# Storing gathered fields one chunk further ahead of the layer-0 loads

## The chip, the cores and the metric

The kernel runs on one core of a Trainium2 chip. The metric is the device time of one execution in microseconds (us). PE is TensorE, DVE VectorE, ACT ScalarE, POOL GpSimd and SP SyncE, which here does nothing but issue DMAs.

## What is computed

A recommendation tower: 40 embedding rows of 32 floats are gathered for each of 512 samples, two compressed-interaction layers combine them, and three dense layers follow. In short:

```python
e = jnp.stack([tbl_f[ids[:, f]] for f in range(40)], axis=1)      # 512 x 40 x 32
h0 = relu(einsum('bid,bjd,ijs->bsd', x, x, W0) + b0)              # layer 0, x = e, 128 outputs
next_hidden, direct0 = h0[:, :64, :], h0[:, 64:, :]
direct1 = relu(einsum('bid,bjd,ijs->bsd', x, next_hidden, W1) + b1)   # layer 1
z = sum(concatenate([direct0, direct1], axis=1), axis=-1)         # 512 x 192
h = concatenate([z, dense_ctx]); h = relu(h @ W_top1 + b_top1); h = relu(h @ W_top2 + b_top2)
y = h @ W_top3
```

## The kernel before

The 512 samples are cut into 32 chunks of 16 samples, so that a chunk has 16 x 32 = 512 columns. The work of one chunk is a *period* of seven steps (the table `PERIOD`): five steps of layer 1 for chunk c and two of layer 0 for chunk c + 3 (`LEAD = 3`). Two periods, an even and an odd chunk, make one loop body; `q` is 0 or 1 for the two buffers of almost everything.

How a step works: ACT copies a slice of `x1` or `s0` to PSUM (`copy_x`, L293). DVE multiplies it with `h1` (layer 1) or `r0` (layer 0) into product tiles `z` or `zv` (`multiply`, L367). A product tile is contracted by PE in one of two ways. A plain unit (kind "N") is an fp32 matmul (L442). A split unit (kinds "P" and "V") is rounded by ACT to `zh` (`round_high`, L310), the remainder `zl` is made by POOL (`low_by_pool`, L398) or DVE (L373), and PE then does three fp32r matmuls (L447, L448, L449). A period has, in units of two tiles, four plain and six split ones of layer 1, and one and a half plain and two split ones of layer 0.

How the data of a chunk travels, and what each letter of this document means:

- gather: POOL copies the chunk's indices (`take_indices`, L406, which waits until the rows buffer of the same parity has been stored) and issues five indirect DMAs (`fetch_rows`, L410) between its other work.
- SF: SP stores the gathered rows to the DRAM scratch `fields` (`store_fields`, two DMAs, L458 and L460).
- L0: SP loads `s0` and `r0` from `fields` (`load_layer0`, six DMAs, L474 and L479), after a wait for that chunk's SF (the semaphore `stored`, L469) and for the multiplication that last read these buffers.
- X: SP loads `x1` (`load_x1`, L488).
- SH: SP stores layer 0's hidden half `hd` to the scratch `hidden` (`store_hidden`, L494), after a wait for ACT's `hd` (L318).
- H: SP loads `h1` (`load_hidden`, L502), after waits for SH of that chunk and for the multiplication that last read this buffer.

Each engine's program is an order written by hand; semaphores alone tie them together. SP's order in the period of chunk c is X(c+1), H(c+1), SF(c+4), SH(c+2), L0(c+4). POOL gathers chunk c + 5 in the period of chunk c. Five chunks are gathered ahead of the loop.

Of the kernel before, what the change touches and what calls it, by code (L numbers as in the profile page):

```python
# [53 lines left out]
GATHER_AT = [0, 1, 2, 3, 4]  # L54
# [7 lines left out]
def body_steps(it):  # L62
    if not isinstance(it, int):
        return list(range(BODY))
    return [k for k in range(BODY) if (it >= 0 if step_of(k)["layer"] == 1 else
                                       0 <= 2 * it + k // STEPS + LEAD < CHUNKS)]


def units_of(it, k):
    if isinstance(it, int) and it < 0:  # L70
        return [("N", 0, step_of(k)["products"][0][2])]
    return step_of(k)["units"]
# [34 lines left out]
def count(what, it, key):  # L107

    place = events(what, it).index(key) + 1
    if isinstance(it, int):  # L110
        return sum(len(events(what, other)) for other in range(FIRST, it)) + place
    return len(events(what, 1)) * it + (len(events(what, -2)) + len(events(what, -1)) + place)
# [49 lines left out]
def build(nc, idx_in, base_in, table, w0a_in, w0b_in, w1_in, b0_in, b1_in,  # L162
# [10 lines left out]
    with ctx:  # L173
# [67 lines left out]
        def need(eng, s, value):  # L241
            if not isinstance(value, int) or value > 0:
                eng.wait_ge(s, value)

        def is_int(it):
            return isinstance(it, int)
# [16 lines left out]
        def exists(it, c):  # L263

            return not is_int(it) or 0 <= 2 * it + c < CHUNKS
# [5 lines left out]
        def half(it, c):  # L271

            return it + c // 2, c % 2

        def scratch(rows_in, it, q, per):
            return rows_in[bass.ds((it * 2 + q) * per, per), :]
# [124 lines left out]
        def take_indices(cit, q):  # L401
            pool = nc.gpsimd

            need(pool, stored[q], 32 * cit)
            col = (cit * 2 + q) * GATHERS
            pool.tensor_copy(idx_slot[:, q, :], idx[:, bass.ds(col, GATHERS)]).then_inc(idx_copied, 1)  # L406
            pool.wait_ge(idx_copied, 2 * cit + (q + 1))

        def fetch_rows(q, g):
            nc.gpsimd.indirect_dma_start(rows[:, q, g * D:(g + 1) * D], None, table,  # L410
                                         bass.IndirectOffsetOnAxis(ap=idx_slot[:, q, g:g + 1].bitcast(u32), axis=0),
                                         ).then_inc(gathered[q], 16)
# [41 lines left out]
        def store_fields(cit, q):  # L454
            sp = nc.sync
            chunk = scratch(fields, cit, q, EXT).rearrange("f (b d) -> (f b) d", d=D)
            sp.wait_ge(gathered[q], 16 * GATHERS * (cit + 1))
            sp.dma_start(chunk[0:F * CB, :].rearrange("(g p) d -> p g d", p=128),  # L458
                         rows[:, q, :].rearrange("p (g d) -> p g d", d=D)).then_inc(stored[q], 16)
            sp.dma_start(chunk[F * CB:EXT * CB, :].rearrange("(g p) d -> p g d", p=128),  # L460
                         rows[:, q, 0:WRAP * CB // 128 * D].rearrange("p (g d) -> p g d", d=D)).then_inc(stored[q], 16)

        def load_layer0(cit, q):
            sp = nc.sync
            if not is_int(cit) or cit > 0:

                bit, c = half(cit, q - 2 - LEAD)
                sp.wait_ge(mul_done, count("product", bit, (c * STEPS + 6, "S")))
            sp.wait_ge(stored[q], 32 * (cit + 1))  # L469
            chunk = scratch(fields, cit, q, EXT)  # L470
            for s in range(2):
                for first, n in PARTS0:
                    at = chunk[4 - 4 * s + first:4 - 4 * s + first + n, :]
                    sp.dma_start(s0[first * BLOCKS:(first + n) * BLOCKS, q, s * COLS:(s + 1) * COLS],  # L474
                                 at.unsqueeze(1).broadcast_to([n, BLOCKS, COLS])).then_inc(s0_loaded[q], 16)
            for first, n in PARTS0:
                windows = bass.AP(tensor=chunk.tensor, offset=chunk.offset + (4 + first) * COLS,
                                  ap=[[COLS, n], [STRIDE * COLS, BLOCKS], [1, 4 * COLS]])
                sp.dma_start(r0[first * BLOCKS:(first + n) * BLOCKS, q, :, :].rearrange("p r n -> p (r n)"),  # L479
                             windows).then_inc(r0_loaded[q], 16)  # L480
# [10 lines left out]
        def store_hidden(cit, q):  # L491
            sp = nc.sync
            sp.wait_ge(hd_done, 2 * cit + (q + 1))
            sp.dma_start(scratch(hidden, cit, q, HALF), hd[0:HALF, q, :]).then_inc(h_stored[q], 16)  # L494
# [54 lines left out]
        def pool_body(it):  # L549
            for k in body_steps(it):  # L550
                c, r = divmod(k, STEPS)
                if r == GATHER_AT[0] and exists(it, c + 5):
                    take_indices(*half(it, c + 5))
                if any(m == "P" for m, _, _ in units_of(it, k)):
                    low_by_pool(it, k)
                if exists(it, c + 5):
                    for g, at in enumerate(GATHER_AT):
                        if at == r:
                            fetch_rows((c + 5) % 2, g)

        def tensor_body(it):
            for k in body_steps(it):
# [2 lines left out]
        def sync_body(it):  # L565
            for c in range(2):
                if exists(it, c + 1):
                    load_x1(*half(it, c + 1))
                    load_hidden(*half(it, c + 1))
                if exists(it, c + 4):  # L570
                    store_fields(*half(it, c + 4))
                if exists(it, c + 2):
                    store_hidden(*half(it, c + 2))
                if exists(it, c + 4):
                    load_layer0(*half(it, c + 4))

        block = ctx.enter_context(nc.Block())

        @block.sync
        def _(sp):  # L580
            sp.dma_start(idx_raw[:, :], idx_in).then_inc(idx_loaded, 16)
            sp.dma_start(idx_base[:, :], base_in).then_inc(idx_loaded, 16)
            sp.dma_start(b0[:, :], b0_in).then_inc(bias_loaded, 16)
            sp.dma_start(b1[:, :], b1_in).then_inc(bias_loaded, 16)
            store_fields(0, 0)
            load_layer0(0, 0)
            store_fields(0, 1)
            load_layer0(0, 1)
            store_fields(1, 0)
            store_hidden(0, 0)  # L590
            load_layer0(1, 0)
            load_x1(0, 0)
            load_hidden(0, 0)
            store_fields(1, 1)
            store_hidden(0, 1)
            load_layer0(1, 1)
            sp.wait_ge(feat_clear, 1)
            sp.dma_start(feat[0:DENSE, 0, :], dense_in).then_inc(top_loaded, 16)
            sp.dma_start(wt1[0:DENSE, 0, :], wt1_in[S1 + HALF:S1 + HALF + DENSE, :]).then_inc(top_loaded, 16)
            sp.dma_start(wt1[HALF:128, 0, :], wt1_in[0:HALF, :]).then_inc(top_loaded, 16)  # L600
            sp.dma_start(wt1[:, 1, :], wt1_in[HALF:HALF + S1, :]).then_inc(top_loaded, 16)
            sp.dma_start(wt2[:, :, :], wt2_in.rearrange("(t p) n -> p t n", p=128)).then_inc(top_loaded, 16)
            sp.dma_start(wt3[:, :], wt3_in).then_inc(top_loaded, 16)
            sp.dma_start(bt1[:, :], bt1_in).then_inc(top_loaded, 16)
            sp.dma_start(bt2[:, :], bt2_in).then_inc(top_loaded, 16)
            for it in range(BODIES):
                sync_body(it)
            sp.wait_ge(top_act, N1 // 128 + N2 // 128 + 1)
            sp.dma_start(out, y[:, :]).then_inc(y_stored, 16)
            sp.wait_ge(y_stored, 16)  # L610

        @block.gpsimd
        def _(pool):
            pool.wait_ge(idx_loaded, 32)
            pool.tensor_tensor(idx[:, :], idx_raw[:, :], idx_base[:, :], ALU.add).then_inc(idx_ready, 1)
            pool.wait_ge(idx_ready, 1)
            for cit, q in ((0, 0), (0, 1), (1, 0), (1, 1), (2, 0)):
                take_indices(cit, q)
                for g in range(GATHERS):
                    fetch_rows(q, g)  # L620
            pool_body(0)
            with pool.Fori(1, BODIES - 3) as it:
                pool_body(it)
            pool_body(BODIES - 3)
            pool_body(BODIES - 2)
            pool_body(BODIES - 1)
# [151 lines left out]
```

## Time and profile before

| what | value |
|---|---|
| median of 3 runs | 797.99 us (797.93 to 801.31) |
| the profiled execution | 799.06 us |
| its span, from the first to the last instruction | 797.2 us |
| PE, DVE, POOL, ACT busy | 90%, 76%, 76%, 52% |
| DMA | 137.21 MB, mean 172 GB/s |
| granted TensorE clock, mean | 0.986 of 2.4 GHz |

The busy time of PE is modelled from pipelined matmuls, so two neighbouring matmuls overlap in the rows; the distance between starts is the better measure. A wait on several semaphores is shown under one of them. SP and POOL rows with "DMA" are issues: what they move runs on afterwards in the DMA engines.

### The profile page before, as it was taken

What the parts mean: (1) busy time and instruction counts of PE and PEld (TensorE: products, weight loads), DVE (VectorE), ACT (ScalarE), POOL (GpSimd) and SP (SyncE); (2) the same over time, 40 slices, a digit from 0 to 9 for tenths busy, and PEclk for the clock granted to TensorE, in tenths of its full rate; (3) what the DMA queues carried; (4) which work ended last, traced back from release to release, by engine and by line L of the source; (5) the groups of instructions that cost most, each with busy time, mean ns of one, the idle gap of its engine ahead of it and who ended that gap; (6) DMA issues with size and microseconds to landing.
All of it is one profiled execution on the core that took longest, in us unless ns stands there. A gap on an engine that the chain in (4) does not pass through costs nothing.

```text
span 797.2 us, 8424 instructions
## 1 busy us (share of the span) xinstructions
PE 717.8 (90%) x2276; PEld 419.3 (53%) x2276; DVE 606.5 (76%) x421; ACT 415.7 (52%) x548; POOL 603.3 (76%) x383
## 2 busy tenths in 40 slices
PE   0468899999999999999999999999999999999998
PEld 0124455655555555555555555555555555565564
DVE  1248578798878788977888889877878799787970
ACT  0214455555555556556555565556555565565542
POOL 5526678978888798888988888888878978666650
PEclk9979899999999999999999999999999999999999
DMA  5688778887888889877878888888878998789500
GB/s 134 168 199 179 177 171 189 193 189 176 182 178 187 168 187 200 187 170 182 184 185 171 188 202 195 180 180 177 188 168 192 189 200 181 182 174 214 119 0 1
DMA packets 66909, 137.21 MB, mean 172 GB/s; under 512 B 41215, under 2 KB 44543, under 8 KB 54735
## 3 DMA queue, kind: packets, MB, share of 16 engines
q1 hardware_dynamic: 61360, 132.25, 74.8%
q0 software_dynamic: 5120, 2.63, 1.9%
q10 hardware_dynamic: 414, 2.17, 0.9%
q8 instruction: 6, 0.10, 0.0%
q14 instruction: 9, 0.07, 0.0%
HBM read 128.63 MB, written 8.39 MB: 172 GB/s over the span
## 4 chain that ended last, share of the span: by engine, by line
DMA 65%; SPq 21%; PE 7%; issue 3%; DVE 2%; POOL 1%; ACT 0%; DVEq 0%; ACTq 0%
DMA fields<-rows 59%; SPq L474 10%; SPq L479 5%; DMA h<-hidden 4%; PE acc L442 3%; SPq L458 2%; SPq L488 2%; SPq L502 2%; DVE z L367 1%; PE acc L723 1%; PE acc L447 1%; DMA r<-fields 1%; PE acc L448 1%; PE acc L449 1%; DMA idx_base<-idx_base_dram 1%
## 5 line engine op out<-in xcount | busy, mean ns | idle before, releaser
L398 POOL TENSOR_TENSOR zl<-z,zh 128x1024 fp32r<-128x1024 f32 x186 | 442.7, 2389 | 111.0 <-ACT zh L310 109.9
L367 DVE TENSOR_TENSOR z<-xr,h 128x2048 f32<-128x2048 f32 (+1 forms) x160 | 297.0, 1858 | 125.7 <-DMA h<-hidden 92.7
L442 PE MATMUL acc<-z,raw 128*128 128x512 f32 (+1 forms) x728 | 352.1, 605 | 41.6 <-DVE z L367 41.5
L310 ACT ACTIVATE zh<-z 128x1024 fp32r<-128x1024 f32 x186 | 196.5, 1056 | 247.4 <-DVE z L367 241.0
L447 PE MATMUL acc<-zh,w1h 128*128 128x512 f32 x384 | 194.7, 507 | 32.3 <-POOL zl L398 32.0
L442 PEld LDWEIGHTS acc<-z,raw 128*128 128x128 f32 (+1 forms) x728 | 139.8, 193 | 150.2 <-issue 132.1
L410 POOL DMA_INDIRECT rows<-table_dram,idx_slot x160 | 155.4, 971 | 31.9 <-issue 22.0
L448 PE MATMUL acc<-zh,w1l 128*128 128x512 f32 x384 | 151.9, 396 | 0.0
L449 PE MATMUL acc<-zl,w1h 128*128 128x512 f32 x384 | 151.5, 395 | 0.0
L367 DVE TENSOR_TENSOR z<-xr,r 120x2048 f32<-120x2048 f32 x64 | 126.2, 2014 | 31.4 <-DMA r<-fields 31.4
L447 PEld LDWEIGHTS acc<-zh,w1h 128*128 128x128 f32 x384 | 72.0, 188 | 119.0 <-POOL zl L398 84.1
L293 ACT ACTIVATE xr<-x 128x512 f32<-128x512 f32 x160 | 94.0, 588 | 14.7 <-DMA x<-fields 14.7
L310 ACT ACTIVATE zh<-zv 128x1024 fp32r<-128x1024 f32 x64 | 65.0, 1016 | 57.4 <-DVE zv L367 56.5
L448 PEld LDWEIGHTS acc<-zh,w1l 128*128 128x128 f32 x384 | 72.5, 189 | 26.7 <-issue 15.7
L449 PEld LDWEIGHTS acc<-zl,w1h 128*128 128x128 f32 x384 | 72.2, 188 | 17.4
L367 DVE TENSOR_TENSOR zv<-xr,h 128x1024 f32<-128x1024 f32 x64 | 78.5, 1227 | 1.1
L373 DVE TENSOR_TENSOR zl<-zv,zh 128x1024 fp32r<-128x1024 f32 x64 | 77.6, 1213 | 0.1
L447 PE MATMUL acc<-zh,w0h 120*128 120x512 f32 x116 | 53.9, 465 | 2.6 <-POOL zl L398 2.5
L293 ACT ACTIVATE xr<-s 120x512 f32<-120x512 f32 x64 | 37.2, 584 | 28.0 <-DMA s<-fields 28.0
L449 PE MATMUL acc<-zl,w0h 120*128 120x512 f32 x116 | 46.3, 399 | 0.0
L448 PE MATMUL acc<-zh,w0l 120*128 120x512 f32 x116 | 46.2, 398 | 0.0
L447 PEld LDWEIGHTS acc<-zh,w0h 120*128 120x128 f32 x116 | 22.0, 189 | 44.2 <-POOL zl L398 40.8
(36 smaller groups left out, 175.3 us busy)
## 6 DMA issues: line engine op xcount, KB each, us to landing
x<-fields SPq DMA_DIRECT2D x32, 1280.0 KB, 13.3
h<-hidden SPq DMA_DIRECT2D x32, 1024.0 KB, 17.4
r<-fields SPq DMA_DIRECT2D x32, 768.0 KB
s<-fields SPq DMA_DIRECT2D x64, 192.0 KB
r<-fields SPq DMA_DIRECT2D x32, 192.0 KB
hidden<-hd SPq DMA_DIRECT2D x32, 128.0 KB, 16.2
s<-fields SPq DMA_DIRECT2D x64, 48.0 KB
rows<-table_dram,idx_slot POOLq DMA_INDIRECT x160, 8.9
```

The lines of the kernel that those rows point to most:

```text
L293: act.activation(xr[0:p, x_slot(it, k), :], source, ACT.Copy).then_inc(x_copied, 1)
L310: act.activation(zh[0:p, at, :, :], source, ACT.Copy).then_inc(high_done, 1)
L367: dve.tensor_tensor(to, x, other, ALU.mult).then_inc(mul_done, 1)
L373: dve.tensor_tensor(zl[:, at, :, :], zv[:, :, :], zh[:, at, :, :].bitcast(f32), ALU.subtract).then_inc(low_vector, 1)
L398: pool.tensor_tensor(zl[0:p, at, :, :], z[0:p, z_slot(k, first):z_slot(k, first) + 2, :], zh[0:p, at, :, :].bitcast(f32), ALU.subtract).th ...
L410: nc.gpsimd.indirect_dma_start(rows[:, q, g * D:(g + 1) * D], None, table, bass.IndirectOffsetOnAxis(ap=idx_slot[:, q, g:g + 1].bitcast(u3 ...
L442: mm = pe.matmul(acc, raw[:, place * S0:(place + 1) * S0], z[0:p, z_slot(k, b), :], start=start, stop=stop)
L447: pe.matmul(acc, wh[:, place, :], high, start=start, stop=False)
L448: pe.matmul(acc, wl[:, place, :], high, start=False, stop=False)
L449: mm = pe.matmul(acc, wh[:, place, :], low, start=False, stop=stop)
L474: sp.dma_start(s0[first * BLOCKS:(first + n) * BLOCKS, q, s * COLS:(s + 1) * COLS], at.unsqueeze(1).broadcast_to([n, BLOCKS, COLS])).then_ ...
L479: sp.dma_start(r0[first * BLOCKS:(first + n) * BLOCKS, q, :, :].rearrange("p r n -> p (r n)"), windows).then_inc(r0_loaded[q], 16)
```

## The change

Two distances are raised by one, and one order is swapped. SP stores the fields of chunk c + 5, no longer c + 4, in the period of chunk c, and it does so after the layer-0 loads and the hidden store. POOL gathers chunk c + 6, no longer c + 5. Ahead of the loop one more chunk is gathered (2, 1 is chunk 5) and one more is stored (2, 0 is chunk 4). No buffer, instruction size or count changes.

```diff
         def pool_body(it):
             for k in body_steps(it):
                 c, r = divmod(k, STEPS)
-                if r == GATHER_AT[0] and exists(it, c + 5):
-                    take_indices(*half(it, c + 5))
+                if r == GATHER_AT[0] and exists(it, c + 6):
+                    take_indices(*half(it, c + 6))
                 if any(m == "P" for m, _, _ in units_of(it, k)):
                     low_by_pool(it, k)
-                if exists(it, c + 5):
+                if exists(it, c + 6):
                     for g, at in enumerate(GATHER_AT):
                         if at == r:
-                            fetch_rows((c + 5) % 2, g)
+                            fetch_rows((c + 6) % 2, g)
...
                     load_hidden(*half(it, c + 1))
                 if exists(it, c + 4):
-                    store_fields(*half(it, c + 4))
+                    load_layer0(*half(it, c + 4))
                 if exists(it, c + 2):
                     store_hidden(*half(it, c + 2))
-                if exists(it, c + 4):
-                    load_layer0(*half(it, c + 4))
+                if exists(it, c + 5):
+                    store_fields(*half(it, c + 5))
...
             load_layer0(1, 1)
+            store_fields(2, 0)
             sp.wait_ge(feat_clear, 1)
...
-            for cit, q in ((0, 0), (0, 1), (1, 0), (1, 1), (2, 0)):
+            for cit, q in ((0, 0), (0, 1), (1, 0), (1, 1), (2, 0), (2, 1)):
                 take_indices(cit, q)
```

SP's queue inside the loop, one period and the two loads that follow it. Before, the layer-0 loads stand behind the store whose semaphore they wait for:

```order
L488 DMA x<-fields 128x1x2560 [waits x_copied]
L502 DMA h<-hidden 128x1x2048 [waits h_stored_odd,mul_done]
L458 DMA fields<-rows 128x5x32 [waits gathered_even]
L460 DMA fields<-rows 128x3x32
L494 DMA hidden<-hd 64x512 [waits hd_done]
L474 DMA s<-fields 96x1x512 [waits stored_even,mul_done]
L474 DMA s<-fields 24x1x512
L474 DMA s<-fields 96x1x512
L474 DMA s<-fields 24x1x512
L479 DMA r<-fields 96x1x2048
L479 DMA r<-fields 24x1x2048
```

The same place in SP's queue with the change:

```order
L488 DMA x<-fields 128x1x2560 [waits x_copied]
L502 DMA h<-hidden 128x1x2048 [waits h_stored_odd,mul_done]
L474 DMA s<-fields 96x1x512 [waits stored_even,mul_done]
L474 DMA s<-fields 24x1x512
L474 DMA s<-fields 96x1x512
L474 DMA s<-fields 24x1x512
L479 DMA r<-fields 96x1x2048
L479 DMA r<-fields 24x1x2048
L494 DMA hidden<-hd 64x512 [waits hd_done]
L458 DMA fields<-rows 128x5x32 [waits gathered_odd]
L460 DMA fields<-rows 128x3x32
```

The seven layer-0 and hidden rows have moved ahead of the field stores, and the store that a layer-0 load waits for is now the last thing of the period before. The hidden store now has the layer-0 loads of its own period ahead of it in the queue.

POOL's queue around the start of the loop's first body, before: after the gathers of chunk 4 one index copy (for chunk 5) stands ahead of the first remainder.

```order
L406 COPY idx_slot<-idx 128x5 [waits stored_even]
L410 DMA rows<-table_dram,idx_slot 128x32 [waits idx_copied]
L410 DMA rows<-table_dram,idx_slot 128x32 x4
L406 COPY idx_slot<-idx 128x5 [waits stored_odd]
L398 TENSOR_TENSOR zl<-z,zh 128x1024 [waits high_done,idx_copied]
```

With the change:

```order
L406 COPY idx_slot<-idx 128x5 [waits stored_even]
L410 DMA rows<-table_dram,idx_slot 128x32 [waits idx_copied]
L410 DMA rows<-table_dram,idx_slot 128x32 x4
L406 COPY idx_slot<-idx 128x5 [waits stored_odd]
L410 DMA rows<-table_dram,idx_slot 128x32 [waits idx_copied]
L410 DMA rows<-table_dram,idx_slot 128x32 x4
L406 COPY idx_slot<-idx 128x5 [waits stored_even]
L398 TENSOR_TENSOR zl<-z,zh 128x1024 [waits high_done,idx_copied]
```

Five more gathers and one more index copy, which waits for the store of chunk 4, now stand ahead of POOL's first remainder; from there on POOL's order is the same, with the other parity of `stored` in each wait.

## Rows read from the trace of the kernel before

**Rows 1.** Waits of SP's queue, whole span: us in total, times, longest.
```profile
SPq L469 <- DMA fields<-rows: 235.7, 29, 9.8
```

**Rows 2.** Waits of the engines, 135.88 to 727.25 us: total, times, longest.
```profile
DVE z L367 <- DMA h<-hidden: 78.1, 20, 4.9
...
DVE z L367 <- PE acc L442: 21.2, 6, 3.7
```

**Rows 3.** SP's issues in one period: start us, us, instruction.
```profile
411.22 2.67 SPq L474 DMA_DIRECT2D s<-fields  x4
...
415.90 0.54 SPq L502 DMA_DIRECT2D h<-hidden  x1
416.49 0.59 SPq L458 DMA_DIRECT2D fields<-rows  x1
...
417.69 8.33 SPq L494 DMA_DIRECT2D hidden<-hd  x1
433.68 2.67 SPq L474 DMA_DIRECT2D s<-fields  x4
```

**Rows 4.** Issue to landing, DMAs of 300 to 700 us: KB each, median us.
```profile
h<-hidden SPq DMA_DIRECT2D x18, 1024.0 KB, 17.4
...
hidden<-hd SPq DMA_DIRECT2D x18, 128.0 KB, 16.3
...
fields<-rows SPq DMA_DIRECT2D x18, 80.0 KB, 16.0
```

**Rows 5.** DVE in order of time: start, us, operation [idle before, releaser].
```profile
135.88 2.29 DVE L367 TENSOR_TENSOR z<-xr,h 128x2048 f32<-128x2048 f32 x1 [2.38 <-DMA h<-hidden]
...
410.79 2.29 DVE L367 TENSOR_TENSOR z<-xr,h 128x2048 f32<-128x2048 f32 x1 [3.87 <-DMA h<-hidden]
...
425.74 3.94 DVE L367 TENSOR_TENSOR z<-xr,r 120x2048 f32<-120x2048 f32 x2
433.41 2.29 DVE L367 TENSOR_TENSOR z<-xr,h 128x2048 f32<-128x2048 f32 x1 [3.72 <-PE acc L442]
...
727.25 2.29 DVE L367 TENSOR_TENSOR z<-xr,h 128x2048 f32<-128x2048 f32 x1 [4.32 <-DMA h<-hidden]
```

**Rows 6.** PE in order of time: within one period, then two starts of the tail.
```profile
421.75 1.88 PE L442 MATMUL acc<-z,raw 128*128 128x512 f32 x4
...
423.70 0.40 PE L448 MATMUL acc<-zh,w1l 128*128 128x512 f32 x1
...
424.87 1.88 PE L442 MATMUL acc<-z,raw 128*128 128x512 f32 x4
...
747.43 1.88 PE L442 MATMUL acc<-z,raw 128*128 128x512 f32 x4
...
763.01 1.88 PE L442 MATMUL acc<-z,raw 128*128 128x512 f32 x4
```

**Rows 7.** POOL in order of time: the index copy that opens that period.
```profile
412.39 0.20 POOL L406 COPY idx_slot<-idx 128x5 int32 x1
```

**Rows 8.** Groups of 411.5 to 434.2 us: busy, mean ns, idle before, releaser.
```profile
L398 POOL TENSOR_TENSOR zl<-z,zh 128x1024 fp32r<-128x1024 f32 (+1 forms) x7 | 16.7, 2390 | 2.6 <-ACT zh L310 2.6
```

**Rows 9.** Stretches: length, busy PE, PEld, DVE, ACT, POOL, clock, DMA share, GB/s.
```profile
413.20:432.60 19.40, 18.28 (x61) 10.77 (x59) 16.39 (x12) 12.84 (x17) 16.45 (x10) 1.00 0.94 206
411.20:433.70 22.50, 21.38 (x70) 12.60 (x69) 18.68 (x14) 12.93 (x17) 18.94 (x13) 1.00 0.83 186
```

**Rows 10.** ACT's relu of the hidden half in that period.
```profile
416.97 0.68 ACT L318 ACTIVATE hd<-acc,b 128x512 f32<-128x512 f32 x1
```

**Rows 11.** POOL near the start: remainders that open chunks 0, 1 and 3.
```profile
66.11 2.36 POOL L398 TENSOR_TENSOR zl<-z,zh 128x1024 fp32r<-128x1024 f32 x1 [2.79 <-ACT zh L310]
...
93.96 2.37 POOL L398 TENSOR_TENSOR zl<-z,zh 128x1024 fp32r<-128x1024 f32 x1 [2.70 <-ACT zh L310]
...
139.34 2.39 POOL L398 TENSOR_TENSOR zl<-z,zh 128x1024 fp32r<-128x1024 f32 x1 [0.17 <-ACT zh L310]
```

**Rows 12.** SP near the start: the layer-0 loads of chunk 3.
```profile
63.13 2.67 SPq L474 DMA_DIRECT2D s<-fields  x4
```

## The prediction

> **What bounds the kernel now.** I read the busy times first. In a typical period PE is busy for 21.38 of 22.5 us [rows 9], so little is to be had before PE itself ends it. Then the waits of SP's queue: 29 times, 8.1 us each, SP stands before L0 and waits for SF, the store of the same chunk [rows 1]. The issues in order of time show it as a ring. SP issues L0 at 411.22, H at 415.90, SF at 416.49, SH at 417.69, and cannot issue the next L0 before 433.68 [rows 3]. SF lands 16 us after its issue although it moves only 80 KB [rows 4]: it queues in the DMA engines behind L0, X and H. 433.68 − 411.22 = 22.5 us, with no computing engine in the ring.
>
> DVE shows who suffers. It opens a chunk at 410.79, is idle for 3.87 us before it, waiting for H, and opens the next at 433.41 [rows 5]. That one is put down to PE L442, but the product buffer it needs was last read three steps earlier; H, issued at 415.90, lands 17.4 us later [rows 4], at 433.3. So I take all these waits to be for H: of the 27 openings from 135.88 to 727.25, 20 go by H's name, six by PE's [rows 2], one by POOL's. The mean period is (727.25 − 135.88) / 26 = 22.74 us [rows 5].
>
> The DMA engines are idle for part of the ring: their share is 0.83 over it, 0.94 in the 19.4 us in which they move something [rows 9].
>
> **What the engines need for a period without that wait.** PE: five starts, from 423.70 to 424.87, are 1.17 us apart, 0.234 each; a split unit of six matmuls is 1.40 us. From 421.75 to 423.70 there is a plain unit and one such start, so a plain unit is 1.95 − 0.23 = 1.72 us [rows 6]. A period has 5.5 plain and 8 split units: 9.46 + 11.2 = 20.7 us. In the tail, where nothing is loaded any more, a period of layer 1 alone has 4 plain and 6 split units, 15.3 us by this count, and takes 763.01 − 747.43 = 15.58 us [rows 6]: 0.3 more. Scaled to the longer period that is 0.4: **21.1 us**.
>
> POOL: of the same period, 433.41 − 410.79 = 22.62 us [rows 5], 2.6 us is waiting for ACT [rows 8]: 20.0 us of its own work, issue gaps of the gathers among them. DVE is busy for 18.7 us of 22.5 [rows 9]. DMA: a period moves 22.5 us x 186 GB/s = 4.18 MB; the stretch in which the queue is full runs at 206 GB/s [rows 9]: 20.3 us if it never stops. So PE is first at 21.1, with POOL and DMA some 1 us behind it.
>
> The Trainium skill, DMA: Bandwidth & Descriptors, Specifications, gives about 358 GB/s from HBM for one core. By it the 4.18 MB would be 11.7 us and the DMA engines would be out of the question; the 206 GB/s of the full stretch disagree, and I go by them, which is what makes the second rival below possible.
>
> **The change in the loop.** L0(c+4) now waits for an SF issued at the end of the period before. The 8.1 us wait goes, and nothing of SP's own 5 us of issues is added. What holds SP next is computing, counted from DVE's opening of chunk c: the layer-0 multiplications end at 425.74 + 3.94, 18.9 us in, for L0; `hd` is ready at 416.97 + 0.68, 6.9 us in, for SH [rows 5, 10]. So L0 for c + 4 goes out 18.9 to 23 us into chunk c − 1, and SH and SF 7 to 9 us into chunk c. In between there is always a big load in the queue, which is why I expect the DMA engines to keep up at 20.3 of 21.1 us.
>
> Two new waits are made. First, SH is now behind L0 in the queue, and H waits for SH. Price: 6.9 us to the issue of SH, then by the old landings 16.3 and 17.4 [rows 4], 40.6 us in all; H is needed two periods after, 42.2 us. It fits by 1.6 us, by more if the queue is shorter than before, as it should be without the burst. Second, POOL's index copy at the start of a chunk waits for an SF issued 9 us into the chunk before, instead of a period earlier. It needs SF to land within about 21.1 + 1.6 (412.39 − 410.79, [rows 7, 5]) − 9 = 13.7 us. Before, it took 16, with X and H issued right ahead of it; now these went out half a period earlier and only the rest of L0 and SH are ahead. L0 is 1.47 MB, 7.1 us at 206 GB/s, issued until 2 us into the chunk, so gone 8 to 9 us in; I take a landing of 3 to 6 us and no wait. This cover is gone if the landing stays at 16, the last rival.
>
> The same 5 gathers a period cost what they did. Gain in the loop: 22.74 − 21.1 = 1.64 us a period. Bounds: 22.74 − 20.7 = 2.0 if PE never starves, and nothing if the ring only closes elsewhere.
>
> **The change at the start.** One more chunk is gathered and stored ahead of the loop, and POOL's first index copy in the loop waits for SF(4), issued behind L0(3), at about 67 (63.13 and some 4 us for the issues of L0, [rows 12, 3]). L0(3) is 7.1 us of transfers and SF about one more, from 65: landing near 74.5, so POOL's opening remainder moves from 66.11 [rows 11] to about 74.5. That stall is half hidden, since chunk 1 waits for H(1) anyway. The next index copy waits for SF(5), behind L0(3), SF(4), the dense layers' weights, X(1), H(1), L0(4) and SH(2): 1.47 + 0.13 + 0.99 + 1.31 + 1.05 + 1.47 + 0.13 + 0.13, with gathers 6.8 MB, 33 us at 206 GB/s from 65, plus 1.5 to land: about 100. Chunk 1's opening remainder goes from 93.96 [rows 11] to about 100.3. From there 21.1 a period: 121.4 and 142.5 for chunks 2 and 3, against 139.34 [rows 11]: 3.2 us lost. Bounds: nothing, if the gathers' stall is hidden by H(1), and 8 us, if nothing of the first stall is made up.
>
> **Sum.** 26 periods from chunk 3 to chunk 29 x 1.64 = 42.6 us, less 3.2 = 39.4. The tail has no loads in either kernel. Against the profiled execution, span 797.2: 757.8, execution 759.7. That execution lies 1.07 us above the median of the runs; by the median, 797.99 − 39.4 = **758.6**.
>
> **The rivals.**
> Likeliest, 0.66: PE bounds the loop at 20.8 to 21.6 us, 745 to 772. At 20.8 the loop gives 50.4 and the start takes 0 to 3; at 21.6 it gives 29.6 and the start takes 3.
> DMA bounds, 0.15: PE's busy stretches and the queue's gaps don't line up, the DMA engines idle 1.5 to 2 us a period behind `hd` or the x copies. 20.3 + 1.5 = 21.8, at most 22.3: gains of 24.4 and 11.4, less the start's 3: 776 to 790. For it: 20.3 is near 21.1. Against: SP is no longer blocked by its own landings, and every load has most of a period in hand.
> No change, 0.09: the seven waits named after PE and POOL mean what they say, and H is only 0.1 us behind the true wait. Then the period stays within 0.1 us of 22.74 and the time within 0.5% (4 us, about what a measurement here can tell from none): 794 to 802. Against: without H, DVE had nothing to wait for after 429.68. The same result comes if H's two landings grow by 4.9 us together: the round trip SH to H then needs 45.5 us, two periods of 22.74.
> Slower, 0.07: POOL waits for SF in every chunk. It decides once SF takes over 13.7 us from an issue 9 us into a chunk. With the old 16 plus 0.6 for the issue of the second store [rows 3, 4], an index copy is possible 9 + 16.6 = 25.6 us after the chunk before opened, so periods are 25.6 − 1.6 = 24.0: 26 x 1.26 = 33 more, 3 at the start: 834; it crosses today's time at a landing near 15.3.
> The Trainium skill, DMA: Bandwidth & Descriptors, Queues, rings and completion order, says that a DMA's completion increment is a strongly ordered write that lands only after every earlier write of that DMA engine. That is the mechanism of both late landings; SF's 16 us for 80 KB agrees [rows 4].
> The rest, 0.03, is a little faster than 745.
>
> **How the numbers follow.** The range for 8 in 10 takes in the likeliest case and most of the DMA-bound one: 745 to 784. Faster by over 0.5%: 0.66 + 0.15 + 0.03 = 0.84; same 0.09; slower 0.07.
>
> **What would show it.** SP's wait L469 gone or near zero, and waits for `hd`, x copies or the multiplications in its place; DVE's opening waits for H gone; PE's starts of a chunk 20.8 to 21.6 us apart with the granted clock still at 1.00, its 2.4 GHz level, as in the rows of before; DMA share about 0.9; POOL's remainder of chunk 1 near 100. I am wrong if a period of 22 us or more stands there with POOL L406 waiting for SF, or DVE for H after a hidden store that landed late.

## The result, and the profile after

The changed kernel takes 748.65 us (median of 4 runs, 746.89 to 750.3) against 799.42 us (4 runs, 797.93 to 801.31): a ratio of 0.9363, 95% interval 0.9327 to 0.940. The forecast was 758.6, with a range of 745 to 784. The profiled execution took 747.48 us, of which 745.6 are its span: 51.6 us less than before. Ratios use runs in the chip's faster state alone; three of the seven runs of the kernel before in the group of the first four edits were in the slower one and are left out of them.

First the page of the changed kernel: busy times, and the chain that ended last.

```profile
PE 687.4 (92%) x2276; PEld 431.2 (58%) x2276; DVE 612.2 (82%) x421; ACT 415.5 (56%) x548; POOL 603.8 (81%) x383
...
PE 85%; DMA 7%; POOL 3%; issue 2%; SPq 2%; DVE 1%; ACT 0%; POOLq 0%; ACTq 0%
```

The chain is now TensorE's own work for 85% of the span. On the page of the kernel before, the chain was 65% DMA and 21% SP's queue. Then the waits of SP's queue over the whole span (us in total, times, longest), which answer to [rows 1]:

```profile
SPq L494 <- ACT hd L318: 180.7, 29, 14.0
SPq L502 <- DVE z L367: 77.9, 22, 3.8
SPq L501 <- DMA hidden<-hd: 65.2, 13, 13.4
SPq L474 <- DVE z L367: 61.8, 22, 3.2
...
SPq L469 <- DMA fields<-rows: 8.1, 4, 7.4
```

The wait of L0 for its store has gone from 235.7 to 8.1 us, and of that 7.4 us are one wait in the start. SP still waits, now mostly for the computing engines: for `hd`, and for the multiplications that free a buffer. It also waits 13 times for SH to land before it issues H (L501), once before; three quarters of that time lies outside 200 to 650 us, and of the 15.8 us inside nothing reaches PE. A queue that waits for its users like this is ahead of them. The issues of one period (start, us, instruction) answer to [rows 3]:

```profile
413.34 0.48 SPq L494 DMA_DIRECT2D hidden<-hd  x1
413.87 0.59 SPq L458 DMA_DIRECT2D fields<-rows  x1
414.50 0.59 SPq L460 DMA_DIRECT2D fields<-rows  x1
415.13 0.55 SPq L488 DMA_DIRECT2D x<-fields  x1
419.36 0.53 SPq L502 DMA_DIRECT2D h<-hidden  x1
423.23 2.67 SPq L474 DMA_DIRECT2D s<-fields  x4
425.94 1.29 SPq L479 DMA_DIRECT2D r<-fields  x2
433.82 0.48 SPq L494 DMA_DIRECT2D hidden<-hd  x1
```

The loads go out in three portions instead of one burst, each when its buffer comes free. The hidden store takes 0.48 us to issue and not 8.33, and it and H now land soon (a median over 200 to 600 us, KB each), where [rows 4] had 16.3 and 17.4:

```profile
h<-hidden SPq DMA_DIRECT2D x19, 1024.0 KB, 9.4
...
hidden<-hd SPq DMA_DIRECT2D x20, 128.0 KB, 2.3
```

DVE's waits are next, 140 to 680 us of the changed kernel. There is none for H left, where [rows 2] had 78.1 us in 20; what ends its idle time is the PSUM copy of ACT:

```profile
DVE z L367 <- ACT xr L293: 19.3, 27, 0.8
...
DVE z L367 <- PE acc L442: 0.9, 3, 0.3
```

And PE, which answers to [rows 6]: its plain units that open a chunk, 3, 4, two in the middle, and 29.

```profile
143.95 1.45 PE L442 MATMUL acc<-z,raw 128*128 128x512 f32 x3
...
164.59 1.88 PE L442 MATMUL acc<-z,raw 128*128 128x512 f32 x4
...
412.27 1.88 PE L442 MATMUL acc<-z,raw 128*128 128x512 f32 x4
...
432.91 1.88 PE L442 MATMUL acc<-z,raw 128*128 128x512 f32 x4
...
680.59 1.88 PE L442 MATMUL acc<-z,raw 128*128 128x512 f32 x4
```

Every period is 20.64 us, from 143.95 to 680.59 without one exception: (680.59 − 143.95) / 26. That is the bare count of the matmuls, 20.66. Another traced execution of the same kernel (`k_after`, below) has three longer periods near the start, 1.2 us in all, so not every execution is this clean. The stretches of the loop (length, busy PE, PEld, DVE, ACT, POOL, granted clock, DMA share, GB/s), first of the changed kernel, then of the one before:

```profile
200.00:600.00 400.00, 400.00 (x1357) 255.94 (x1356) 367.08 (x253) 252.03 (x332) 374.47 (x234) 1.00 0.92 205
```

```profile
200.00:600.00 400.00, 380.39 (x1231) 224.33 (x1229) 328.83 (x230) 228.22 (x300) 338.16 (x212) 1.00 0.83 183
```

PE is busy for all 400 us in the changed kernel and for 380.39 in the one before; the granted clock is 1.00 (2.4 GHz) in both.

Where the 51.6 us come from. In the kernel before, PE opened chunks 3 and 29 at

```profile
140.59 1.88 PE L442 MATMUL acc<-z,raw 128*128 128x512 f32 x4
...
729.68 1.52 PE L442 MATMUL acc<-z,raw 128*128 128x512 f32 x3
```

so 26 periods took 589.1 us, and now 536.6: 52.4 us gained. The start lost 143.95 − 140.59 = 3.4 us. From chunk 29 to the end it was 67.5 us and is 65.0: 2.5 gained, since that chunk too was opened by a late H: PE opened chunk 30 17.75 us after chunk 29 and does so now after 15.28. 52.4 − 3.4 + 2.5 = 51.5.

The start, POOL in order of time (start, us, operation, idle before it), answers to [rows 11]:

```profile
76.39 0.19 POOL L406 COPY idx_slot<-idx 128x5 int32<-128x5 int32 x1 [7.32 <-DMA fields<-rows]
76.67 2.33 POOL L398 TENSOR_TENSOR zl<-z,zh 128x1024 fp32r<-128x1024 f32 x1
...
100.22 0.19 POOL L406 COPY idx_slot<-idx 128x5 int32<-128x5 int32 x1 [3.50 <-DMA fields<-rows]
100.49 2.36 POOL L398 TENSOR_TENSOR zl<-z,zh 128x1024 fp32r<-128x1024 f32 x1
...
121.37 0.19 POOL L406 COPY idx_slot<-idx 128x5 int32 x1 [0.71 <-DMA fields<-rows]
...
142.19 2.41 POOL L398 TENSOR_TENSOR zl<-z,zh 128x1024 fp32r<-128x1024 f32 x1 [0.16 <-POOL idx_slot L406]
```

Chunk 1 opens at 100.49 where it did at 93.96, chunk 3 at 142.19 where it did at 139.34.

### The profile page after: what moved, and what is told of

Read it like the earlier page. It is cut to its first block, busy times and chain, and to the rows that moved or that the text cites. A ratio compares the mean times of both kernels' runs of the same rounds, so it can differ in the third digit from the quotient of the medians.

```text
span 745.6 us, 8411 instructions
## 1 busy us (share of the span) xinstructions
PE 687.4 (92%) x2276; PEld 431.2 (58%) x2276; DVE 612.2 (82%) x421; ACT 415.5 (56%) x548; POOL 603.8 (81%) x383
## 4 chain that ended last, share of the span: by engine, by line
PE 85%; DMA 7%; POOL 3%; issue 2%; SPq 2%; DVE 1%; ACT 0%; POOLq 0%; ACTq 0%
PE acc L442 37%; PE acc L447 15%; PE acc L448 15%; PE acc L449 15%; DMA fields<-rows 5%; POOL rows L410 2%; SPq L474 1%; PE acc L724 1%; DMA r<-fields 1%; POOL zl L398 1%; DMA idx_base<-idx_base_dram 1%; DVE z L367 0%; SPq L479 0%; DMA rows<-table_dram,idx_slot 0%; PE xr L719 0%
## 5 line engine op out<-in xcount | busy, mean ns | idle before, releaser
L447 PE MATMUL acc<-zh,w1h 128*128 128x512 f32 x384 | 203.5, 530 | 14.4 <-POOL zl L398 14.4
L324 ACT ACTIVATE direct<-acc,b 128x512 f32<-128x512 f32 x32 | 22.0, 687 | 93.8 <-PE acc L449 93.8
L447 PE MATMUL acc<-zh,w0h 120*128 120x512 f32 x116 | 69.0, 595 | 0.0
```

The costliest lines, as they stand in the source:

```text
L324: act.activation(direct1[:, q, :], acc1[:, q, :], ACT.Relu, bias=b1[:, :]).then_inc(direct1_done, 1)
L447: pe.matmul(acc, wh[:, place, :], high, start=start, stop=False)
```

## The experiments

The theory: the ring in SP's queue (L0 waits for SF, SF queues behind X and H) set the period of before, and after the change PE's own work sets it. The rivals: the order rather than the distance matters; POOL or the DMA engines pace the loop and PE's full time is a coincidence; the start is bound by bytes, or by POOL's stall. Times of different groups of runs come from different chips, so ratios to the kernel before are compared, or periods read from the traces. The changed kernel itself has a ratio of 0.9363 on one chip and 0.9403 on another, and in the group of `a`, `b`, `c` and `e` the runs of the kernel before that count lie between 786.12 and 794.5 us, so that these four ratios are good to 0.9% only. A few us between kernels of different groups can't be told by them.

### The distances alone

Edit, on the changed kernel: SP's order goes back.

```diff
-                if exists(it, c + 4):
-                    load_layer0(*half(it, c + 4))
+                if exists(it, c + 5):
+                    store_fields(*half(it, c + 5))
                 if exists(it, c + 2):
                     store_hidden(*half(it, c + 2))
-                if exists(it, c + 5):
-                    store_fields(*half(it, c + 5))
+                if exists(it, c + 4):
+                    load_layer0(*half(it, c + 4))
```

> The stores and gathers stay one chunk further ahead, but SP's order goes back to X, H, SF, SH, L0 (SF now of chunk c+5). If the distance alone breaks the ring (my theory), L0 never waits for a landing, PE still bounds the loop at 20.64 us a period and the time is 747 to 751. If the order matters too, because L0 now stands behind the hidden store that is issued 7 to 10 us into the chunk and the DMA engines idle until then, a period grows to 21.5 or more and the time is 770 or more.

Measured: 743.63 us, ratio 0.9403 (0.9315 to 0.9491). The loop stands at PE's 400.00 of 400 us again:

```profile
200.00:600.00 400.00, 400.00 (x1361) 256.56 (x1360) 368.41 (x254) 250.68 (x330) 372.60 (x234) 1.00 0.92 203
```

So the distance alone breaks the ring, and in this execution the order adds nothing in the loop. The time is below the expected one. Its POOL opens chunk 1 at 95.52, against 100.49 in the changed kernel. To see whether the few us are real, both kernels ran again in one group, five rounds each.

> The changed kernel once more, on the chip of the two below, to settle differences of a few us that chips blur. Expected: a ratio of 0.936 plus or minus 0.003 to the kernel before, about 748.

> The distances alone, with SP's old order, on the same chip. If the order of the change costs a few us at the start (SF(5) lands behind L0(4): POOL opens chunk 1 at 100.49 against 95.52), it is 3 to 5 us below the changed kernel. If the two are the same and the chips made the difference, within 1.

Measured: 747.66 us (six runs from 745.54 to 750.03), ratio 0.9403 (0.937 to 0.9436), and 743.74 us, ratio 0.9346 (0.9316 to 0.9376). The first ratio lies above the expected 0.936 ± 0.003, the second kernel is 3.9 us below the first, as expected. The intervals of the ratios just touch, so I take some 4 us, with the sign likely and the size rough. The order of the change costs a little at the start rather than helping: SF of chunk 5, for which POOL's index copy waits, stands behind six more loads and SH there, and POOL opens chunk 1 at 99.14 against 94.94.

In the loop it is the other way round. The traced execution of the distances alone, the slowest of its six, has waits for H again between 139 and 270 us, and SP waits there for gathers (48.0 us in 7 waits):

```profile
DVE z L367 <- DMA h<-hidden: 10.6, 5, 3.0
```

PE's seven periods from 139.62 to 287.39 are 3.3 us longer together than at 20.64. So with SP's old order the ring is broken, but the first periods can still lose some us to a late H.

### The store first, at the old distances

Edit, on the kernel before:

```diff
+                if exists(it, c + 4):
+                    store_fields(*half(it, c + 4))
                 if exists(it, c + 1):
                     load_x1(*half(it, c + 1))
                     load_hidden(*half(it, c + 1))
-                if exists(it, c + 4):
-                    store_fields(*half(it, c + 4))
```

> Edit of the kernel before: distances of before (stores four, gathers five ahead), but SF stands first in SP's period, ahead of X and H. Theory A, the ring of before was long because SF queued behind X and H: now L0 waits only for an SF issued long ago, and PE bounds the loop at 20.64 with the cheap start of before: 744 to 752. Theory B, the distance is needed because SF at the head must wait for this chunk's gathers, which land about 5 us into the chunk, and X and H are then late by it: H lands about 19.5 us into the chunk, at 20.6 it is too late, so 21 to 22 us a period and 765 to 785.

Measured: 744.5 us, ratio 0.9415 (0.9334 to 0.9496). No deeper store or gather is needed at all: it is enough that SF doesn't queue behind X and H of its own period. The mechanism of theory B is there too, but small. The waits of DVE and of SP between 200 and 650 us:

```profile
DVE z L367 <- DMA h<-hidden: 32.1, 15, 3.9
```

```profile
SPq L458 <- DMA rows<-table_dram,idx_slot: 305.1, 22, 14.3
```

SP waits 13.9 us a period for the gathers and H comes late in 15 of some 22 chunks, so PE's openings of chunks 3 and 28 are at 138.34 and 658.75, 20.82 us a period and not 20.64. That costs 4.5 us over the loop, about what the cheap start (nothing more is gathered ahead; PE opens chunk 3 5.6 us earlier than in the changed kernel) gives back.

### One unit of PE's work changed

Edit, on the changed kernel: the second half of layer 1's step 3 becomes a plain unit.

```diff
-    dict(layer=1, n=3, products=[("S", 0, 4)], units=[("N", 0, 2), ("P", 2, 2)]),
+    dict(layer=1, n=3, products=[("S", 0, 4)], units=[("N", 0, 4)]),
```

> The changed kernel, with the second half of layer 1's step 3 contracted as plain fp32 instead of split: PE gets 1.72 instead of 1.40 us of matmuls, POOL loses one remainder of 2.39 us and ACT one rounding of 1.06 a period. If PE bounds the loop, each of about 29 periods grows by 0.32 (and two at the end): 748.65 + 9.5, 756 to 760. If POOL (or ACT) is what really paces PE, the time falls by up to 1 us a period: 720 to 745.

Measured: 770.88 us, ratio 0.9742 (0.9653 to 0.983). Slower, although POOL and ACT have less to do, so the amount of their work does not pace the loop. But the time lies 11 us above the expected 756 to 760. PE's openings of three chunks, and the one wait in them:

```profile
253.13 1.88 PE L442 MATMUL acc<-z,raw 128*128 128x512 f32 x4
...
258.30 0.50 PE L447 MATMUL acc<-zh,w1h 128*128 128x512 f32 x1 [0.49 <-POOL zl L398]
...
274.85 1.88 PE L442 MATMUL acc<-z,raw 128*128 128x512 f32 x4
...
295.80 1.88 PE L442 MATMUL acc<-z,raw 128*128 128x512 f32 x4
```

One period is 20.95 us, 20.64 plus the 0.31 that the edit adds to PE. The other is 21.72, with an early remainder of POOL that comes late. PE's floor moved as computed; every second period also fell off it. DVE's waits between 200 and 650 us point at the reason:

```profile
DVE z L367 <- PE acc L442: 15.6, 11, 1.5
```

That is 1.4 us in every second of some 22 periods, where the changed kernel has 0.9 us in 3 waits between 140 and 680. A plain unit holds its product buffers until PE is through, where a split one gives them back when POOL is. So the extra plain unit probably delays DVE and with it the remainder; no run separates that.

### More for the DMA engines

Edit, on the changed kernel: behind each H a load of the same data into a buffer that nobody reads, a quarter of it (512 columns) or all (2048).

```diff
+            need(sp, extra_loaded[q], 16 * cit)
+            sp.dma_start(extra[:, q, :],
+                         scratch(hidden, cit, q, HALF).rearrange("(v b) n -> v (b n)", b=HB)[:, 0:512]
+                         .unsqueeze(1).broadcast_to([HV, XU, 512])).then_inc(extra_loaded[q], 16)
```

> The changed kernel with 0.26 MB more to move in each period: behind every H, SP also loads a quarter of it into a buffer that nobody reads. Theory A, the DMA floor as I worked it out (4.18 MB at 206 GB/s is 20.3 us): 4.44 MB take 21.6 us, the DMA engines become the bound, and 28 periods grow by 0.9 each: 771 to 777. Theory B, the 206 GB/s were not the rate of a full queue (in the loop of the changed kernel 205 GB/s go at a share of 0.92, which would be 223 at a share of 1): 19.9 us, PE still bounds and the time is 748 to 751.

> The same with the whole of H loaded twice, 1.05 MB more, 5.23 MB a period, so that the DMA engines must be the bound. Theory A, 206 GB/s: 25.4 us a period, 748.65 + 28 x 4.7, about 882. Theory B, 223 GB/s: 23.5 us, about 828. The rule that HBM gives one core 358 GB/s (a figure that the Trainium skill states): 14.6 us, so no change. The period and the GB/s of the loop give the rate itself.

Measured with a quarter: 752.78 us, ratio 0.943 (0.9395 to 0.9466); with all: 834.82 us, ratio 1.0461 (1.0397 to 1.0525). The loop of each:

```profile
200.00:600.00 400.00, 398.79 (x1350) 254.20 (x1349) 365.24 (x252) 248.56 (x329) 372.87 (x233) 1.00 0.99 217
```

```profile
200.00:600.00 400.00, 366.98 (x1193) 228.90 (x1193) 325.30 (x222) 219.74 (x290) 328.96 (x205) 0.97 0.99 222
```

With a quarter more, all but two periods of the loop stay at 20.64 us at 217 GB/s; those two, of 21.00 and 22.29, cost 2.0 us, and the start costs 2.7 more (chunks 1 and 2 open 25.75 us apart at PE, chunk 3 at 146.66). With all of it the DMA engines give 222 GB/s at a share of 0.99: 5.23 MB / 222 = 23.6 us, and PE's openings from chunk 3 to 26, 156.74 to 702.38, are 23.7 apart. Theory A is out in both. The rate of theory B holds, though its times were missed by 2 us (748 to 751) and 7 (828). In the second, POOL's index copies wait for SF (51.1 us in 17 waits between 200 and 600 us): the wait of the prediction's slower rival exists, once the queue is full.

### The start

Edit, on the changed kernel: the eight loads for the dense layers, from `sp.wait_ge(feat_clear, 1)` on, are moved behind SP's loop.

> The changed kernel, with the eight loads for the dense layers (1 MB) moved from ahead of the loop to behind SP's loop. If the start is bound by bytes in the queue (my theory: 1 MB is 4.8 us at 206 GB/s ahead of X(1), H(1) and SF(5)), POOL's opening of chunk 1 comes 3.5 us earlier (from 100.49 to about 97, where its own work of chunk 0 ends) and the time falls by 3 to 5 us, to 744 to 746. If the start is bound by POOL's stall on SF(4) alone (opening of chunk 0 at 76.67), nothing changes: 748 to 750.

Measured: 744.58 us, ratio 0.9422 (0.934 to 0.9503). POOL opens chunk 1 at 96.78, as expected, and PE chunk 3 at 140.43 where the two traces of the changed kernel have 143.95 and 142.07. The bytes ahead of SF thus count; but the changed kernel did not run in this group and the ratio is not lower than its own, so that the whole time falls by 3 to 5 us is likely and not shown.

> The distances of the changed kernel, SP's old order, and the dense layers' loads behind the loop (the two edits that each gave about 4 us). If they act on the same few microseconds of the start (chunk 2's opening by PE is at 119.20 with the one and 119.79 with the other), the time stays at 743 to 744. If they add up, it is 739 to 741. The loop stays at 20.64 us in both.

Measured: 745.37 us, ratio 0.934 (0.9312 to 0.9368), POOL's opening of chunk 1 at 97.12. The time is 1 us above the expected 743 to 744. The ratio is that of the distances alone (0.9346), so no gain of the second edit on top of the first can be seen: the two act on the same few us.

What is left is POOL's wait for the store of chunk 4. Edit, on that kernel: later steps for the gathers.

```diff
-GATHER_AT = [0, 1, 2, 3, 4]
+GATHER_AT = [3, 3, 4, 5, 6]
```

> As the kernel above, with POOL's index copy and gathers moved from the steps 0 to 4 of a period to the steps 3, 3, 4, 5 and 6. If POOL's stall on the store of chunk 4 at the start (7.3 us, the opening of chunk 0 at 76 instead of 66) delays everything after it, chunk 0 now opens at 66 and the time falls by 4 to 8 us against that kernel, to 734 to 739. If chunk 1 waits for its H load anyway, it falls by at most 2. If the gathers now land too late for SP's stores, the period leaves 20.64 us and the time rises above 750.

Measured: 741.48 us, ratio 0.9299 (0.927 to 0.9327). That is 3.9 us below the kernel above, where 4 to 8 were expected. PE opens chunk 1 at 92.91 where the kernel above does at 100.42, but its periods are 20.77: 0.13 x 28 = 3.6 us given back. PE is busy for 400.00 of 400 us here too, so a full busy share does not tell 20.77 from 20.64; only the distances between starts do. So the early steps were kept in the loop, and the later ones used in the first body alone:

```diff
+                gather_at = [3, 3, 4, 5, 6] if is_int(it) and it == 0 else GATHER_AT
-                if r == GATHER_AT[0] and exists(it, c + 6):
+                if r == gather_at[0] and exists(it, c + 6):
```

> Distances alone, old order, dense layers' loads behind the loop, and the later gather steps (3, 3, 4, 5, 6) only in the first loop body; from chunk 2 on POOL gathers in steps 0 to 4. The kernel with later gathers everywhere opened chunk 1 about 7.5 us earlier but lost 0.13 us in each period (20.77 against 20.64). If both are what they seem, the loop is back at 20.64 and the start keeps its gain: 735 to 738. If the gain of the start is lost on the way back to the early steps, because POOL's stall is only moved, 741 to 744.

Measured: 739.84 us, ratio 0.9305 (0.9271 to 0.9338). POOL near the start:

```profile
68.81 4.69 POOL L398 TENSOR_TENSOR zl<-z,zh 128x1024 fp32r<-128x1024 f32 x2
76.37 0.19 POOL L406 COPY idx_slot<-idx 128x5 int32<-128x5 int32 x1 [2.87 <-DMA fields<-rows]
...
98.60 2.37 POOL L398 TENSOR_TENSOR zl<-z,zh 128x1024 fp32r<-128x1024 f32 x1 [1.70 <-ACT zh L310]
```

The stall of 7.3 us is 2.9. The loop is back at 20.64, but PE's first periods are 21.94 and 22.15, so 3 of the 7.5 us of the start are lost again, as the second expectation said in part; the time lies between the two (735 to 738 and 741 to 744). In one group of runs this kernel is the fastest, 7.8 us below the changed one (739.84 against 747.66); against the kernel with later gathers everywhere no difference can be told.

## Why the prediction was right, and where it was off

**The bound.** This held. The ring L0, X, H, SF in SP's queue set the period: taking SF out of it by distance or by order gives 20.64 to 20.82 us. The reading that the seven openings put down to PE and POOL were waits for H as well holds too: between 140 and 680 us DVE no longer waits for H, and for PE only 0.9 us in all. The trace of before shows it too. The H that was issued at 415.90, ahead of an opening put down to PE, took from issue to landing:

```profile
h<-hidden SPq DMA_DIRECT2D x1, 1024.0 KB, 17.0
```

It landed at 432.9, and DVE opened at 433.41. Over all 27 openings, the seven among them, DVE starts 0.02 to 0.46 us after the last part of its H has landed; in the changed kernel H is there 15 us ahead from chunk 11 on.

**The period without it.** The mechanism was right and the size off. The count of matmuls gave 20.66; I added 0.4 from the tail, where a period was 0.3 above its count, and said 21.1. It is 20.64, also below the 20.8 to 21.6 of the likeliest case and of the signs to look for. The step that failed is the one from the tail to the loop. The tail of the changed kernel has the same period, with no late H anywhere:

```profile
695.87 1.88 PE L442 MATMUL acc<-z,raw 128*128 128x512 f32 x4
...
711.43 1.88 PE L442 MATMUL acc<-z,raw 128*128 128x512 f32 x4
```

15.56 us, where the one ahead of it takes the bare 15.28. PE waits in it for remainders of POOL, and why they are late there is open. The 0.3 us come up in the tail, where the steps of layer 0 are missing, and PE does not lose them in the loop. That is 0.46 us x 26 = 12 us, of which 2 go off again because PE's own openings of before are 22.66 us apart and not the 22.74 of DVE's.

**The DMA engines.** The floor of 20.3 us was too high. I divided the bytes by 206 GB/s without the share of 0.94 that stands in the same row of [rows 9]; 206 / 0.94 is 219, and the loaded loops show 217 and 222. So the floor is about 4.18 / 0.222 = 18.8 us, and the rival that they bound had less for it than 0.15. The Trainium skill's figure (DMA: Bandwidth & Descriptors, Specifications: about 358 GB/s from HBM for one core) is not met by this mix of reads and writes in any run here; the highest mean of a loop is 222 GB/s.

**The two new waits.** In most of the loop neither costs anything, as predicted: SH lands after 2.3 us and H after 9.4, not 16.3 and 17.4, and POOL's index copy doesn't wait for SF. But SF's landing of 3 to 6 us was wrong for the first periods. In the second trace of the changed kernel (`k_after`), SF's second store takes this long from issue to landing, first between 140 and 230 us, then between 230 and 640:

```profile
fields<-rows SPq DMA_DIRECT2D x5, 48.0 KB, 15.9
```

```profile
fields<-rows SPq DMA_DIRECT2D x19, 48.0 KB, 2.0
```

While the queue is still full from the start, SF lands as late as in the kernel before, beyond the 13.7 us of the prediction, and POOL waits for it in three chunks (0.59, 0.39 and 0.65 us), the last of them:

```profile
203.22 0.19 POOL L406 COPY idx_slot<-idx 128x5 int32 x1 [0.65 <-DMA fields<-rows]
```

PE's periods there are 20.95, 20.95 and 21.21: the slower rival for 1.2 us. Both waits are large in the kernel with all of H loaded twice, where SP waits 105.2 us for SH and POOL 51.1 for SF between 200 and 600 us. The Trainium skill (DMA: Bandwidth & Descriptors, Queues, rings and completion order) says that a completion increment lands only after all earlier writes of its DMA engine. The traces agree: the same 128 KB store lands in 2.3 us or 16.3 by what is ahead of it.

**The start.** Predicted 74.5 and 100.3 for POOL's openings of chunks 0 and 1, measured 76.67 and 100.49; predicted loss 3.2 us, measured 2.9 by POOL and 3.4 by PE. The first opening came 2.2 us later than predicted, and the 0.2 us at the second are in part luck. This stretch of the changed kernel, in the columns of [rows 9], shows why:

```profile
65.00:98.70 33.70, 21.25 (x65) 13.38 (x64) 22.59 (x17) 15.66 (x21) 22.39 (x16) 0.80 1.00 221
```

The DMA engines moved 33.7 x 221 = 7.4 MB before SF(5) had landed, where the sum had 6.8 MB at 206 GB/s; more bytes at a higher rate took the same time. The tail, which I took to be the same, gained 2.5 us.

**The sum.** SP's own issues are 6.7 us a period by the rows above, not 5; nothing was worked out from that. 42.6 for the loop was 52.4, −3.2 for the start was −3.4, and 0 for the tail was +2.5: 12.1 us, the distance between the 759.7 forecast for the profiled execution and its 747.48.

## What to carry to other kernels

When an issuing queue waits for a small store to land, look at what is ahead of that store in the DMA queue: the landing is as late as the whole burst before it, and either a period more of distance or a place ahead of the big loads removes it. Where another engine then becomes the bound, its floor is its bare count of work; don't add what it idles in a stretch with another mix of work, as the tail is here. And divide a rate by the share of time in which the DMA engines were busy before using it as a floor.

Extra distance is paid at the start: everything stored ahead of the loop stands in the same queue as the first chunk's loads. Here SP's order and the place of POOL's first waits were worth some 4 us each. And for the first periods behind such a start, small stores still land as late as before.

## What the runs showed that I had not expected

A loop of 26 periods at the bare count of TensorE's matmuls, with DVE at 92% and POOL at 94% busy beside it, and in that execution no wait that reaches TensorE. And in the kernel that loads H twice the granted clock fell inside the loop, to a mean of 0.97 between 200 and 600 us and 0.85 between 300 and 323, where PE was busy for only 19.23 of 23 us. POOL had waited 5.78 us for SF, PE then stood still for 3.77 us before 305.19, waiting for POOL's remainder, and in the five us after it the granted clock is 0.50, the level of 1.2 GHz: the fp32r matmuls start 0.43 us apart instead of 0.23. So a wait for the DMA engines was paid a second time.
